# Layer 1's weight maxima spread by TensorE instead of a DRAM row, and a new order of scatters and bias additions on GpSimd

**Profile.** How to read it: one execution, slowest core, us unless ns; L and a number is a source line. 1 busy time by engine, 2 the same in 40 slices (tenths; PEclk the granted TensorE clock), 3 DMA queues, 4 the chain that set the end, 5 groups by cost and what they waited for, 6 DMA issues and landing times.

```text
span 701.2 us, 10800 instructions
## 1 busy us (share of the span) xinstructions
PE 620.8 (89%) x3391; PEld 309.7 (44%) x3391; DVE 431.1 (61%) x947; ACT 310.6 (44%) x604; POOL 198.8 (28%) x191
## 2 busy tenths in 40 slices
PE   2378999999999999799698798979899999999991
PEld 2223444444444456444243344544445455454540
DVE  6998999989975757749977672523433333233330
ACT  3779997998985242443242331222412222222220
POOL 5010100101000168245732242224343334424311
PEclk9999999999999989899989999999999999999996
DMA  8314451411512991376178374444333434443310
GB/s 233 117 57 146 159 189 60 181 57 52 186 73 68 314 294 58 56 227 239 54 218 172 136 287 125 74 119 143 107 116 100 143 95 143 122 133 117 99 59 17
DMA packets 45172, 93.73 MB, mean 134 GB/s; under 512 B 12367, under 2 KB 12879, under 8 KB 45041
## 3 DMA queue, kind: packets, MB, share of 16 engines
q1 hardware_dynamic: 31664, 47.96, 21.4%
q0 software_dynamic: 13440, 44.87, 21.0%
HBM read 64.74 MB, written 32.45 MB: 139 GB/s over the span
## 4 chain that ended last, share of the span: by engine, by line
PE 69%; DVE 13%; issue 7%; DMA 5%; ACT 3%; SPq 1%; DVEq 0%; POOL 0%; ACTq 0%; POOLq 0%
PE ring L1568 12%; PE ring L1315 9%; PE ps_z L1335 9%; PE ps_a L1530 8%; PE ps_a L1522 6%; PE ring L1494 6%; PE ps_a L1335 5%; PE ring L1433 3%; PE ps_a L1494 2%; DMA wrow<-wm_dram 2%; DMA out_dram<-tb,tab 2%; PE ring L1473 1%; DVE inv_bc L1081 1%; PE ps_z L1506 1%; DMA prev<-out_dram,tab 1%
## 5 line engine op out<-in xcount | busy, mean ns | idle before, releaser
L1568 PE MATMUL ring<-h,csel 128*128 (+1 forms) x396 | 89.1, 379 | 0.0
L1016 DVE TENSOR_SCALAR hotA<-iota,col_c 125x480 f16<-125x480 f16 x320 | 87.1, 338 | 0.0
L668 ACT ACTIVATE zt<-iota,nslo_c 125x128 f16<-125x128 f16 x256 | 80.9, 388 | 0.5 <-issue 0.5
L1315 PE MATMUL ring<-hotA,hotB 125*128 125x480 f16 x320 | 75.4, 365 | 5.7 <-DVE hotB L1019 3.9
L1335 PE MATMUL ps_z<-Wr,hT 128*128 128x512 f16 (+1 forms) x312 | 74.6, 379 | 0.0
L1530 PE MATMUL ps_a<-W,agT 128*128 x276 | 65.1, 387 | 7.3 <-DVE agT L1260 4.8
L1253 DVE SCALAR_TENSOR_TENSOR ahl<-ring,tab,ahl 128x512 f16<-128x512 f32 x23 | 17.3, 751 | 87.9 <-ACT ahl L786 87.9
L1522 PE MATMUL ps_a<-W,hsel 128*128 x276 | 63.4, 379 | 0.9 <-DVE hsel L1230 0.9
L1494 PE MATMUL ring<-W0ab,aT 128*128 128x512 f16 (+1 forms) x264 | 59.7, 386 | 4.2 <-DVE h L1194 4.2
L1568 PEld LDWEIGHTS ring<-h,csel 128*128 128x128 f16 (+1 forms) x396 | 38.8, 98 | 45.8
L772 ACT ACTIVATE tb<-tb,tab 128x512 f32<-128x512 f32 x23 | 16.6, 722 | 94.4 <-DVE tb L1238 94.4
(11 more groups left out here) (254 smaller groups left out, 975.5 us busy)
## 6 DMA issues: line engine op xcount, KB each, us to landing
W<-in_L_gnn_Wl_dram POOLq DMA_DIRECT2D x10, 1024.0 KB, 7.0
R_dram<-Rout SPq DMA_DIRECT2D x36, 256.0 KB
H_dram<-h SPq DMA_DIRECT2D x36, 256.0 KB
W<-in_L_gnn_Wr_dram POOLq DMA_DIRECT2D x6, 1024.0 KB, 9.3
b1r<-in_L_gnn_bl_dram SPq DMA_DIRECT2D x23, 256.0 KB, 3.7
h<-R_dram SPq DMA_DIRECT2D x4, 1024.0 KB
h<-R_dram SPq DMA_DIRECT2D x3, 1280.0 KB, 8.3
CT_dram<-cts SPq DMA_DIRECT2D x9, 320.0 KB, 3.6
```

The costliest lines, as they stand in the source:

```text
L668: nc.scalar.activation(absB[:, g % 2, c, :], iota16[0:EP, 0:P], ACT.Abs, bias=nslo_c[:, c, g:g + 1]).then_inc(S["absB_ready"], 1)
L1016: ins = V.tensor_scalar(hotA[:, u, c, :], iota16[0:EP, :], cols[:, c, gi], None, ALU.is_equal)
L1315: mm = T.matmul(ring[u][:, 0:AW], hotB[:, u, c, :], hotA[:, u, c, :], start=(start and c == 0), stop=(stop and c == CH - 1))
L1568: mm = T.matmul(ring[0][:], columns_of(i)[0:ROWS[s], s, :], hrow(s, b), start=False, stop=(s == NT - 1 and b == 1))
```

**Timings so far.**

| | before |
|---|---|
| median time | 702.93 us |
| profiled execution, its span | 702.96 us, 701.2 us |
| TensorE busy | 620.8 us (89%) |
| VectorE busy | 431.1 us (61%) |
| ScalarE, GpSimd busy | 310.6 us (44%), 198.8 us (28%) |
| chain of waits, by engine | PE 69%, DVE 13%, issue 7%, DMA 5% |
| chain: DMA wrow<-wm_dram | 2% |
| first matmuls of layer 0 on the chain, first of layer 1 | 300.62 us, 421.38 us |

**Task.**

```python
h = jnp.maximum(_layernorm(x, axis=-1), 0.0)                 # x: 1250 x 512
gates = softmax(h @ gate_W + gate_b); top_v, top_i = top_k(gates, 2)
deg = segment_sum(ones, dst); inv_deg = where(deg > 0, 1 / max(deg, 1), 0)
def sage_conv(h, W_l, b_l, W_r):
    aggr = segment_sum(h[src], dst) * inv_deg                # 40000 edges
    return aggr @ W_l + b_l + h @ W_r
for e in range(4):                                           # Wl, Wr: 4 x 2 x 512 x 512
    g = h
    for l in range(2):
        g = relu(sage_conv(g, Wl[e, l], bl[e, l], Wr[e, l]))
    expert_outs.append(g)
out = x + sum over the two best experts of top_v * expert_outs[top_i]
```

**Patch.** The maximum over the partitions is taken by a transpose on TensorE, a reduction of one row on VectorE and a matmul with a row of ones, for experts 0 to 2; expert 3 keeps the DRAM row. GpSimd issues all 20 scatters before any bias addition, and adds the bias of tile k from the tenth on once tile k - 10 of layer 0 is full. The slots are computed at aggregate tile 4 instead of 6, several other pieces move by a few tiles, and ScalarE evacuates the transposed counts before it waits for the next aggregate tile.

```diff
@@ SyncE
             for j in range(NT):
-                if j == 6:
-                    spread_out(0)
-                if j == 9:
-                    spread_in(0)
                 sp.wait_ge(S["ct_evac"], 2 * (j + 1))
...
                 store_h(k)
-                if k in (9, 17):
-                    spread_out(1 + (9, 17).index(k))
-                if k in (12, 20):
-                    spread_in(1 + (12, 20).index(k))
-                if k == 14:
+                if k == 2:
                     sp.wait_ge(S["tab_scat"], 16 * TOP_K * NT)
...
-                if k == 19:
+                if k == 16:
                     sp.wait_ge(S["w1_lo"], 2)
@@ GpSimd
-            pool.wait_ge(S["wins_ready"], 1)
-            with pool.If(need_slow == 0):
-                for k in range(2 * NT):
-                    add_bias(k)
             pool.wait_ge(S["tab_pre"], 16)
             pool.wait_ge(S["slots_ready"], 1)
-            for s in range(4):
+            for s in range(TOP_K * NT):
                 place(s)
             pool.wait_ge(S["wl_lo"], 2)
             load_pair(5)
-            for s in range(4, NT):
-                place(s)
...
-            pool.wait_ge(S["w1_lo"], 1)
-            load_b(1)
-            for s in range(NT, TOP_K * NT):
-                place(s)
-            for k in range(2 * NT, KT):
-                pool.wait_ge(S["l0_full"], k - (15 if k < 3 * NT else 8))
+            for k in range(KT):
+                if k >= NT:
+                    pool.wait_ge(S["l0_full"], k - NT + 1)
                 add_bias(k)
-                if k == 26:
+                if k == 12:
+                    pool.wait_ge(S["w1_lo"], 1)
+                    load_b(1)
+                if k == 21:
                     pool.wait_ge(S["wl_lo"], 4)
                     load_pair(6)
-                if k == 30:
+                if k == 25:
...
-                if k == 34:
+                if k == 35:
                     pool.wait_ge(S["w1_lo"], 3)
                     load_pair(7)
@@ ScalarE
-                if i == 8:
+                if i == 7:
                     wl_high(1)
+                if i >= 2:
+                    ct_half(2 * (i - 2))
+                    ct_half(2 * (i - 2) + 1)
                 act.wait_ge(S["agg0_scaled"], i + 1)
                 nc.scalar.activation(aT[:, 0, c, n0:n0 + w], ring[i % SLOTS][:, 0:w], ACT.Copy
                                      ).then_inc(S["agg0_hi"], 1)
-                if i >= 2:
-                    ct_half(2 * (i - 2))
-                    ct_half(2 * (i - 2) + 1)
...
-                if k in (0, 16, 24):
-                    w1_high((0, 16, 24).index(k))
+                if k in (0, 13, 22):
+                    w1_high((0, 13, 22).index(k))
@@ VectorE
+            def w1_row(e):
+                dve.wait_ge(S["w1max_T"], e + 1)
+                link(V.tensor_reduce(bound[:, 0:1], bound_row(e), AX.X, ALU.max))
+                link(V.tensor_scalar(bound[:, 1:2], bound[:, 0:1], TINY, None, ALU.max))
+                V.tensor_scalar(bound.ap().bitcast(I32)[:, 2:3], bound.ap().bitcast(I32)[:, 1:2], 0x7F800000, None,
+                                ALU.bitwise_and).then_inc(S["w1row"], 1)
...
                 if i == 4:
+                    slots()
+                if i == 6:
                     wl_low(0)
-                if i == 6:
-                    slots()
                 if i == 7:
                     w1_max(0)
+                if i == 8:
+                    wl_low(1)
                 if i == 10:
-                    wl_low(1)
+                    w1_row(0)
...
-                if k in (16, 24):
-                    w1_scales(1 + (16, 24).index(k))
-                if k in (9, 17):
-                    w1_max(1 + (9, 17).index(k))
+                if k in (11, 20):
+                    w1_row(1 + (11, 20).index(k))
+                if k in (13, 22):
+                    w1_scales(1 + (13, 22).index(k))
+                if k in (8, 17):
+                    w1_max(1 + (8, 17).index(k))
                 for m in range(2):
-                    if k - m in (2, 18, 26):
-                        w1_low((2, 18, 26).index(k - m), m)
+                    if k - m in (2, 15, 24):
+                        w1_low((2, 15, 24).index(k - m), m)
@@ TensorE
+            def bounds_T(e):
+                pe.wait_ge(S["w1max"], e + 1)
+                if e:
+                    pe.wait_ge(S["ct_evac"], 2 * NT)
+                T.transpose(bound_row(e), wmx[:], ident[:]).then_inc(S["w1max_T"], 1)
+
+            def spread_bound(e):
+                pe.wait_ge(S["w1row"], e + 1)
+                T.matmul(bound_column(e), ones_row, bound[:, 2:3], start=True, stop=True).then_inc(S["w1all"], 1)
...
-                if i == 5:
+                if i == SLOTS:
                     ranks()
+                if i == 10:
+                    bounds_T(0)
...
+            spread_bound(0)
             for k in range(KT):
+                if k in (11, 20):
+                    bounds_T(1 + (11, 20).index(k))
+                if k in (13, 22):
+                    spread_bound(1 + (13, 22).index(k))
```

More of the change, by code:

```diff
@@ L233, in sage_moe_kernel @@
         tab_dram = nc.dram_tensor("tab_dram", [NS * P, 8], I32, kind="Internal").ap()
-        LG, IC = 64, 256
+        LG, IC, WT, WB = 64, 256, 384, 320
         PX, TT = 0, 64
@@ L250, in sage_moe_kernel @@
                  "agg0_hi agg0_lo w0max w0all w0scale wr_hi wr_lo r_full r_evac hotB_ready edge_cols "
-                 "mean_ready dev_ready absB_ready ct_ps ct_evac ct_stored wl_hi wl_lo w1max w1max_out w1max_in w1scale "
+                 "mean_ready dev_ready absB_ready ct_ps ct_evac ct_stored wl_hi wl_lo w1max w1max_T w1row w1all w1max_out w1max_in w1scale "
                  "w1_hi w1_lo wins_ready rank_ps slots_ready eidx_ready tab_scat tab_in pre_ready nodes_ready "
@@ L295, in columns_ps, with bound_row, bound_column @@
             return ps_ct if i == 0 else ps_c
+        def bound_row(e):
+            return ps_a[1][0:1, WT:WT + P] if e == 0 else ps_z[0][0:1, 0:P]
+        ones_row = row[0:1].rearrange("p k g -> p (k g)")[:, 0:P]
+        bound = chk3
+        def bound_column(e):
+            return ps_a[1][:, WB:WB + 1] if e == 0 else ps_z[1][:, 0:1]
         UNITS = 2 * KT
@@ L352, in spread_in @@
             def spread_in(e):
-                sp.wait_ge(S["w1max_out"], 16 * (e + 1))
+                sp.wait_ge(S["w1max_out"], 16)
                 sp.dma_start(wrow[:], wm_dram[e].partition_broadcast(P)).then_inc(S["w1max_in"], 16)
@@ L515, in _ @@
             load_pair(5)
-            for s in range(4, NT):
-                place(s)
-            with pool.If(need_slow != 0):
-                for k in range(2 * NT):
-                    add_bias(k)
-            pool.wait_ge(S["w1_lo"], 1)
-            load_b(1)
-            for s in range(NT, TOP_K * NT):
-                place(s)
-            for k in range(2 * NT, KT):
-                pool.wait_ge(S["l0_full"], k - (15 if k < 3 * NT else 8))
+            for k in range(KT):
+                if k >= NT:
+                    pool.wait_ge(S["l0_full"], k - NT + 1)
                 add_bias(k)
-                if k == 26:
+                if k == 12:
+                    pool.wait_ge(S["w1_lo"], 1)
+                    load_b(1)
+                if k == 21:
                     pool.wait_ge(S["wl_lo"], 4)
                     load_pair(6)
-                if k == 30:
+                if k == 25:
                     pool.wait_ge(S["tab_in"], 16)
@@ L973, in w1_max @@
                                 ).then_inc(S["w1max"], 1)
-            def w1_scales(e):
-                dve.wait_ge(S["w1max_in"], 16 * (e + 1))
-                link(V.tensor_reduce(tmpw[:, 2:3], wrow[:], AX.X, ALU.max))
-                link(V.tensor_scalar(tmpw[:, 0:1], tmpw[:, 2:3], TINY, None, ALU.max))
+            def w1_row(e):
[4 more added lines that the diff above has]
+                                ALU.bitwise_and).then_inc(S["w1row"], 1)
+            def w1_scales(e):
+                if e < E - 1:
+                    dve.wait_ge(S["w1all"], e + 1)
+                    link(V.tensor_copy(tmpw[:, 0:1], bound_column(e)))
+                else:
+                    dve.wait_ge(S["w1max_in"], 16)
+                    link(V.tensor_reduce(tmpw[:, 2:3], wrow[:], AX.X, ALU.max))
+                    link(V.tensor_scalar(tmpw[:, 0:1], tmpw[:, 2:3], TINY, None, ALU.max))
                 power(0, S1, IS1, e, 1)
@@ L1074, in _ @@
                     wr_low(e)
+            V.memset(ones_row, 1.0)
             V.memset(done_mark[:, 0:1], 0.0).then_inc(S["C_ready"], 1)
@@ L1489, in _ @@
                     pe.wait_ge(S["slots_ready"], 1)
+                    pe.wait_ge(S["w1scale"], 1)
                 else:
```

**Outcome.** The edit cost 1.2% of the run time.

The changed kernel took 711.92 us (median of 4 runs, 709.39 to 715.32) against 702.85 us for the kernel before on the same chip: a ratio of 1.0121, 95% interval 1.008 to 1.0162. It is 1.2% slower, where 695 us was forecast. The profiled execution is the slowest of the four, 715.32 us, so over 3 us of what its trace shows beyond the kernel before is not in the median.

The account below looks back on a forecast made before the run. TensorE was taken to be on the chain of waits almost without a break, so its idle time and the reduced clock set the time. 6.5 + 12.5 - 12 = 7 us, 8 with smaller gaps: 695 us, range 687 to 703.

Parts of the forecast that it names:

- The start of layer 0: Before layer 0: earlier slots and ScalarE evacuating first give back 6.5 us, so layer 0 starts near 294 instead of 300.6.
- The old gaps go: In layer 0: TensorE's gaps of 5.71 and 3.45 us and the slow matmuls after them go, about 12.5 us gained.
- The delay of the splits: Early layer 0: first bias tile ready near 301, expert 0's layer 1 weight split ends near 316 beside unpaced bias additions.
- TensorE's wait before tile 11: Layer 0: TensorE reaches tile 11 near 323, expert 1's maximum ends near 332; 9 us of new idle time.
- Further lateness: In the sum for layer 0: 1 us allowed for a further late VectorE.
- The slow clock: Layer 0: 2 us lost after the new tile 11 wait; slow matmuls after the two old gaps, about 3.5 us, go.
- The slower case that was named: Start of layer 0: runs of additions block splits, expert 1's maximum ends near 345, two more collisions, 706 us; slower 0.09.

**Why the prediction was wrong.**

The main cause of the slower time is that GpSimd's first twenty bias additions now run in layer 0, thirteen and seven in a row, beside two weight splits of VectorE that cannot proceed with them. The splits took 9.37 and 9.30 us instead of 2.34. TensorE waits for VectorE at tiles 8 and 11, 6.61 and 13.09 us. With these additions cut to 8 of 512 columns both splits took 2.34 us and the kernel went from 1.0121 to 0.9952 of the time before, 12 us; with ten of them done earlier and nothing left out it went to 0.9946. With either, the changed kernel is faster than the one before, as was forecast, and within some 4 us of the 695 us (0.9946 of 702.9 us is 699.1).

The second cause, nearly as large, is where the pieces around the weight maxima stand. TensorE transposes a maximum three tiles after VectorE computes it, and VectorE now does both splits of expert 1's layer 1 weights before the maximum of expert 2. Moved three tiles later together, with the additions as they are, the kernel took 0.9976 of the time before, 10 us less than the changed kernel. In its trace the 13.09 us wait before tile 11 became two of 5.09 and 3.92 us, and the 7.18 us wait before tile 20 was gone; expert 2's maximum, ahead of the splits again, ended 0.7 us after TensorE had reached tile 20. So of 11.2 us of idle time saved, about 4 go to the later transpose, and about 6.5 to the order on VectorE (an estimate from that trace; no run moved one without the other). With the later places and short additions together the kernel took 0.9762.

Ratios are to the kernel before on the same chip. The kernels with short additions leave out most of the bias of experts 0 and 1; the one with ten additions earlier does all of the work. So 0.9762 shows that the two causes add. What a kernel with the whole bias would gain by mending both was not run.

Point by point:

- **The start of layer 0: right, and undersized.** 6.5 us were forecast, 8.7 came. The slots took 6.4 us without additions beside them, ScalarE evacuated in time, and TensorE was busy for all of the 20 us in which it had worked 14.81. With all twenty additions put back ahead of the scatters, beside the slots, these took 18.2 us and layer 0 began at 301.8. What ScalarE's new order gives by itself no run shows.
- **The old gaps go: half right.** The 5.71 us gap by a split of 8.83 us and the 3.45 us gap by the DRAM row are no longer where they were. That split took 2.33 us in the changed kernel. But the collision was not removed, it was moved to other splits: the forecast took it out of the sum at one place and did not put it in at the next.
- **The delay of the splits: the step that failed.** The forecast had the first bias tile ready near 301 (302.4 was measured) and the two splits of expert 0's layer 1 weights end near 316. Without any wait they would have ended near 314.5, so the forecast left some 1.5 us for additions in their way, about one of 1.25 us. They ended at 321.5, since the first one took 9.37 us and so waited 7.0. A row of the kernel before had already shown a split that waited 6.5 us beside a run of seven. The third split, that of expert 2's layer 0 weights, waited 7.0 us as well and was not in the sum at all. So the failed step is the price of VectorE's splits beside the additions: some 1.5 us where 14 us were lost.
- **TensorE's wait before tile 11: right in kind, too small.** Forecast: a maximum that ends near 332 and 9 us of idle time. Measured: 342.05 and 13.09 us. With short additions, close to the case that the sum described, it was 8.13 us, and with GpSimd's old order, where the first split began 5.1 us earlier in layer 0, it was 2.96 us. So the idea that the scatters, going first, make the first bias tile late and this wait long is borne out.
- **Further lateness: 1 us allowed, 13.8 measured.** A gap of 6.61 us before tile 8 and one of 7.18 us before tile 20 were missed. The last is 7.17 to 7.18 us in three kernels, with full additions, short ones and ten of them first, so the first twenty additions do not change it. It comes from the two splits of expert 1's layer 1 weights (3.57 and 3.31 us), which the change put ahead of expert 2's maximum on VectorE; the forecast did not mention that. With the splits behind the maximum and the transposes later it was gone.
- **The slow clock: undersized.** 2 us were forecast as a loss, after 3.5 us gained at the old gaps. Layer 0 without its idle time took 112.4 us against 108.6 before, 3.9 us more; the clock that was granted after the long gaps was 0.50 and 0.54 of full speed.
- **The slower case that was named** had this mechanism, with a maximum near 345 and 706 us, and a slower kernel was given a chance of 9%. The mechanism was right and the maximum near (342.05). The 8.83 us row spoke for a larger chance. The case had no part for the 7.18 us gap, which has another source.

In numbers: the sum was 6.5 + 12.5 - 12 us. The trace has + 8.7 before layer 0 and - 18.5 in it. In layer 0 the idle time went from 12.2 to 26.9 us, and the clock took the rest. The 2.6 us lost after layer 0 are this execution's: six other kernels, with the same work there, took 277.5 to 279.1 us against its 282.4. Restoring the DRAM row in the changed kernel gave 1.0142, so in this order TensorE's way to spread the maxima is no slower than the row that it replaces.

**What to carry to other kernels.**

When work is moved on GpSimd, list what VectorE does in the new place. Price an operation of VectorE with two SBUF inputs there at up to the whole run of GpSimd operations beside it, and not at one of them: the waits here went from 0.5 to 8.2 us, and most long ones ended only with the run. A wait put into TensorE's in-order stream belongs where the slowest producer is surely done. Three tiles after the maximum were too few here; the PSUM slots take up part of VectorE's lateness only where no such wait comes first. Then look at what stands ahead of the awaited result on VectorE: two splits moved in front of a maximum cost as much as a badly placed wait. And when a stall disappears from one place, ask which mechanism made it and whether the new order brings it back elsewhere.

**What the runs showed of the hardware.**

- A split of VectorE (two SBUF inputs, 128 x 2048) and an addition of GpSimd (two SBUF inputs, 128 x 512) exclude each other: the split took up to 10.5 us beside a run of additions instead of 2.34, and the addition that a split got in front of took 3.30 us instead of 1.25. The Trainium skill, SBUF — State Buffer, section "Who interferes with whom", says that a VectorE instruction with two SBUF inputs contends with a GpSimd instruction that reads SBUF; its section "Summary: rules for kernel authors" adds that the second one to issue blocks until the first is finished. This case agrees in that the two exclude each other.
- Being blocked until the first is finished does not describe how long the wait was. A waiting split of 2.34 us of work was passed over by additions that began after it: by five (9.37, 9.30 and, in the kernel before, 8.83 us), by six (10.5 us in two kernels), by four (8.10 us) and by two (5.40 us, and 5.82 with GpSimd's old order). All but the 9.37 and the 5.40 us splits got their turn only when the run had ended. But it need not be so. In the kernel before, one such split beside a run of twenty additions was let in after the addition under way, and lost 0.5 us:

```profile
252.07 26.58 POOL L482 TENSOR_TENSOR h<-h,b0r 128x512 f32<-128x512 f32 x20 [9.65 <-DVE wins L1106]
...
264.89 2.83 DVE L962 SCALAR_TENSOR_TENSOR W0ab<-W,sc,W0ab 128x2048 f16<-128x2048 f32 x1
```

- Small operations with one SBUF input, such as a cast or a copy of 128 x 4 or less, took 1.19 us beside a run instead of 0.17, about one addition each. Why one split waits for a run and another, or a small operation, for a single addition stays open.
- VectorE's operations that read PSUM and one SBUF tensor were not slowed: 0.74 us beside the runs of additions as elsewhere, and the maximum, with one SBUF input, took 4.40 to 4.42 us in all kernels, also where an addition ran beside it (4.41 us with the transposes later).
